# Loading the PSUM places of eight products by themselves, in the middle of the step before

### Which function is being tuned?

```python
in_idx  = kq_map[0] // KVOL        # kq_map[0] is src, KVOL = 125
kidx    = kq_map[0] % KVOL
out_idx = kq_map[1]                # dst
attn = jnp.einsum('phd,phd->ph', nq[out_idx], nk[in_idx] + npos[kidx])
msg  = attn[:, :, None] * v[in_idx]
out  = jax.ops.segment_sum(msg, out_idx, num_segments=N)
out  = out.reshape(N, C) @ Wo + bo
return out + x
```

### What was edited?

The load of the turn's 32 places is taken apart into loads of eight. The first eight are loaded at the turn's head; the eight of each later step are loaded between the fourth and the fifth product of the step before it. The products, their order and the waits stay.

```diff
-            def count_edges(i):
+            def ring_slots(q):
 
                 _, slots = nc.values_load_multi_w_load_instructions(
-                    slotE[0:1, bass.ds(i * TURN_A, TURN_A)], engines=(mybir.EngineType.PE,), min_val=0,
+                    slotE[0:1, bass.ds(q * STA, STA)], engines=(mybir.EngineType.PE,), min_val=0,
                     max_val=(RING - 1) * P,
                     skip_runtime_bounds_check_because="masked to the ring where the table is made")
+                return slots
+
+            def count_edges(i):
+
+                slots = ring_slots(i * AOPS)
                 for u in range(AOPS):
                     done(pe, "adj_oh", i * AOPS + u)
                     done(pe, "adj_out", i * AOPS + u - 2)
+                    here = slots
                     for r in range(STA):
+                        if r == STA // 2 and u + 1 < AOPS:
+                            slots = ring_slots(i * AOPS + u + 1)
                         e, j = divmod(r, GA)
-                        last = pe.matmul(flat[:, bass.ds(slots[u * STA + r], P)], ohA[u][:, 2 * e, :, j],
+                        last = pe.matmul(flat[:, bass.ds(here[r], P)], ohA[u][:, 2 * e, :, j],
                                          ohA[u][:, 2 * e + 1, :, j], start=False, stop=True, skip_group_check=True)
                     last.then_inc(S("adj_sum"), 1)
             groups(pe, count_edges)
```

### Where does the old version spend its time?

How to read it: one execution, slowest core, us unless ns; L and a number is a source line. 1 busy time by engine, 2 the same in 40 slices (tenths; PEclk the granted TensorE clock), 3 DMA queues, 4 the chain that set the end, 5 groups by cost and what they waited for, 6 DMA issues and landing times.

```text
span 1921.7 us, 63690 instructions
## 1 busy us (share of the span) xinstructions
PE 1480.9 (77%) x20546; PEld 1145.5 (60%) x20547; DVE 1293.2 (67%) x2789; ACT 392.0 (20%) x1103; POOL 789.0 (41%) x807
## 2 busy tenths in 40 slices
PE   4566669957777777777348884599999999999776
PEld 2344533245666666656336663578888888888623
DVE  7766655277877777778888876656666666666602
ACT  0255530011111111111221111122222222222200
POOL 0000000047777777777100000556666666666100
PEclk8655569978988989999769997799999999999987
DMA  1000024235554554555113330653333333333310
GB/s 32 4 0 0 0 90 179 90 69 107 115 111 111 110 113 108 114 109 113 35 30 102 103 101 22 244 162 83 83 85 84 85 85 84 83 84 83 127 22 11
DMA packets 207697, 162.11 MB, mean 84 GB/s; under 512 B 121634, under 2 KB 192683, under 8 KB 205614
## 3 DMA queue, kind: packets, MB, share of 16 engines
q1 hardware_dynamic: 143437, 78.44, 14.1%
q0 software_dynamic: 25344, 38.98, 10.1%
q10 hardware_dynamic: 38880, 44.25, 8.9%
HBM read 123.73 MB, written 36.87 MB: 84 GB/s over the span
## 4 chain that ended last, share of the span: by engine, by line
PE 51%; DMA 15%; DVE 14%; issue 9%; SPq 6%; POOL 3%; ACT 2%; ACTq 1%; DVEq 0%; POOLq 0%
PE ps L543 11%; PE ps L830 10%; DMA adj<-xl_table,idx 8%; PE ps L766 7%; PE ps L532 5%; SPq L305 5%; DMA xl_rows<-adj 4%; PE ps L656 3%; PE ps L640 3%; PE ps L852 3%; DVE low L1206 3%; PE ps L798 3%; POOL adj L476 3%; PE ps L666 2%; DMA low<-step_ids 1%
## 5 line engine op out<-in xcount | busy, mean ns | idle before, releaser
L476 POOL DMA_INDIRECT adj<-xl_table,idx x396 | 394.8, 997 | 520.7 <-DMA idx<-srcI 400.3
L476 POOL DMA_INDIRECT adj<-a_table,idx x396 | 389.8, 984 | 480.4 <-DMA a_table<-adj 289.4
L543 PEld LDWEIGHTS ps<-low,adj 128*128 128x128 bf16 x12768 | 460.8, 100 | 92.8 <-issue 59.2
L543 PE MATMUL ps<-low,adj 128*128 128x64 bf16 x12768 | 493.4, 197 | 25.2 <-issue 14.9
L1258 DVE TENSOR_TENSOR adj<-low,adj 128x512 bf16<-128x512 f16 x1072 | 423.7, 416 | 19.6 <-DMA low<-step_ids 19.5
L532 PE MATMUL ps<-low 128*128 x3192 | 421.1, 210 | 0.0
L532 PEld LDWEIGHTS ps<-low 128*128 128x128 bf16 x3192 | 293.3, 101 | 5.1
L830 PE MATMUL ps<-low 128*128 128x128 f32 x1056 | 256.1, 324 | 1.5 <-ACT low L993 1.4
L1457 DVE TENSOR_TENSOR low<-ps,adj 128x384 f32<-128x384 f32 x132 | 73.5, 557 | 197.5 <-PE ps L798 197.5
L830 PEld LDWEIGHTS ps<-low 128*128 128x128 f32 x1056 | 158.1, 189 | 26.8 <-issue 2.3
L640 PE MATMUL ps<-low 128*128 128x128 bf16 x768 | 108.9, 295 | 81.1 <-issue 59.5
(11 more groups left out here) (301 smaller groups left out, 1568.3 us busy)
## 6 DMA issues: line engine op xcount, KB each, us to landing
low<-step_ids ACTq DMA_DIRECT2D x270, 160.0 KB
xl_rows<-adj SPq DMA_DIRECT2D x132, 128.0 KB
adj<-xl_rows SPq DMA_DIRECT2D x132, 128.0 KB, 2.1
adjacency<-adj SPq DMA_DIRECT2D x8, 2048.0 KB, 7.5
adj<-adjacency SPq DMA_DIRECT2D x8, 2048.0 KB, 18.7
adj<-in_edge_attr_dram SPq DMA_DIRECT2D x540, 8.0 KB
adj<-xl_table,idx POOLq DMA_INDIRECT x396
adj<-a_table,idx POOLq DMA_INDIRECT x396
```

What stands on the lines that cost most here:

```text
L476: pool.indirect_dma_start(dst(r, j), None, table[:, :], bass.IndirectOffsetOnAxis(idx[u][:, r * G + j:r * G + j + 1], 0)) \
L543: last = pe.matmul(kv[s % SLOTS][:, 0:C], ohS[s % SLOTS][:, b, :], table(part, b), start=b == 0 and part == 0, stop=b == NB - 1 and part = ...
```

### What were the times without the change?

| | |
|---|---|
| median of three runs | 1930.43 us (1925.3 to 1932.55) |
| the profiled execution, its own time | 1923.48 us |
| its span in the profile | 1921.7 us |
| counts stage, L640's first and last product | 91.3 to 263.6 us |
| busy in 90 to 264.5 us (174.5 us): TensorE's products | 108.91 us |
| VectorE | 112.74 us |
| ScalarE | 98.85 us |
| granted TensorE clock, mean of that stretch | 0.53 of full speed |

### What happened to the run time?

Change in run time: +1.3%.

The kernel with the change took 1949.8 us (median of 4 runs, 1949.06 to 1952.19) beside 1927.87 us for the kernel before (4 runs, 1923.68 to 1932.55). The ratio is 1.0127, with a 95% interval of 1.0102 to 1.0152: 1.3% slower, about 22 us. The profiled execution took 1952.19 us, its span is 1950.4 us.

A forecast was written before the change was run, and what follows sets the result against it. TensorE's instruction stream was taken to bound the counts stage; 0.26 us of longer loads and 0.3 us around three more, likeliest 0.5 us a turn, over 24 turns add about 12 us: 1942 us, range 1924 to 1956 us.

The forecast's parts named there:

- What bounds the stage: Counts stage: TensorE's instruction stream sets the pace, 7.32 us a turn; VectorE and ScalarE are busy 113 and 99 of 174.5 us.
- Nothing hides a load in mid step: Middle of a counts-stage step: address sums start within about 0.1 us of weight loads, so products stop for nearly all its length.
- The load's own time: Counts-stage turn: four loads of eight at 0.597 us take 2.39 us against 2.13 for one of 32, 0.26 us more.
- the 0.1 us around a load: Address sum before each load and first use behind it: estimated 0.1 us, so 0.3 us a turn for three more loads.
- The likeliest sum: Added time for each of 24 counts-stage turns: 0.26 to 0.85 us, likeliest 0.5, about 12 us more in all.
- The strongest way to the other side: Counts stage: loads vanish behind products, ScalarE paces at 1.21 us a step, turn 4.9 us, kernel 1872 us; chance of faster 0.18.

### Why was the prediction right, and where its size was off?

**The main cause.** The change made the kernel 1.3% slower (1949.8 us against 1927.87 us, ratio 1.0127 [1.0102, 1.0152]) because it turned one register load of a turn into four, on an instruction stream of TensorE that runs less than 0.1 us ahead of the array and so has nothing in store for it while it loads. Each load stops the products for its whole length and about 0.18 us more: three new pauses of 0.76, 0.76 and 0.79 us came, and the one at the turn's head fell only from 2.91 to 1.38 us. That is 0.78 us more for a turn of 7.3 us, and the 768 products of the counts stage stretch over 191.6 us instead of 172.3 us.

**What bounds the stage was right.** The prediction said that TensorE's instruction stream sets the pace, and VectorE and ScalarE keep up with time to spare. With the stream relieved of seven of eight address sums, and all else as before, the kernel took 1880.57 us beside 1924.18 us (a step's eight products shared one place, the other seven were left out).

**Nothing hides a load in mid step: right, and shown.** The prediction read it from the address sums, which start no more than 0.1 us ahead of the weight loads that they serve. With the four loads moved to the heads of their own steps, a border's pause grew from 0.20 to 0.96 us, the same 0.76 us as in mid step, and the products stretched over 191.2 us: the position neither costs nor saves. Even the four products behind a load in mid step waited, though they do not need its places. The reason is the stream's missing lead. Where a step's eight products share a place, so that the stream makes one address sum for a step, a load began before the array had run out of products: 0.6 us before with one load of 32 at the head, and 0.2 to 0.4 us before with the changed kernel's three loads in mid step, whose pauses shrank from 0.77 us to between 0.25 and 0.40 us. The Trainium skill, in "Perfetto Trace Analysis", section "Sequencer Loop", says that a sequencer pushes engine instructions into a queue and runs control instructions itself. If a register load counts as one, which the page does not say, it need not stop the array as long as the queue holds something. By that rule the trace agrees in both cases: with products 0.2 to 0.6 us ahead part of the load was hidden, and with less than 0.1 us ahead nothing of it was. Whether it is the sum's 37 ns or another part of a product with an address of its own that eats the lead was not taken apart.

**The load's own time was right.** From a row of another stage the prediction took 0.597 us for eight places; they took 0.592 us. Four of them are 0.24 us more than the 2.133 us of the one load, where 0.26 us had been reckoned.

**The step that was off is the 0.1 us around a load.** It was estimated from the 37 ns address sums and the 0.20 us between steps, and measured 0.18 us (0.77 us of pause less 0.592 us of load), in which the load's own address sum alone is 51 ns. Three times a turn that is 0.54 us and not 0.3. The likeliest sum had been 0.5 us for a turn, 12 us in all; it came to 0.78 us, to 19.3 us over the stage, and to 22 us in the kernel, nearly twice the forecast. The range of 0.26 to 0.85 us held it, as did that of the time (1924 to 1956 us). The price by number bore this out: with two loads of sixteen the stage's products stretched by 6.9 us, with four of eight by 19.3 us.

**The strongest way to the other side did not come, but exists.** It was that the loads vanish behind products and ScalarE sets the pace at 1.21 us for a step, a turn of 4.9 us. That is nearly what the changed kernel does when a step's products share a place: 4.87 us for a turn and 1875.54 us for the kernel, though each load in mid step still shows a pause of 0.25 to 0.40 us. Its condition, a stream that runs ahead of the array, is not met where each product has a place of its own.

**What stays open.** The medians differ by 22 us and the counts stage by 19.3 us. The profiled executions differ by 9 us more, of which 6.4 us are 64 products of line 512 that found the clock at 1.2 GHz in the one and at 0.96 of 2.4 GHz on average in the other. Whether the change has a part in that is not shown: of the kernels that load places in mid step three met 1.2 GHz there and one the higher clock, in one execution each. Nor is the time behind the counts stage the same in every kernel: with the four loads at the heads of their steps the products stretched by 18.9 us and the median rose by 29 us, and with the changed kernel's loads and shared places they shrank by 57.0 us and the median fell by 48.6 us. So the counts stage leaves up to 10 us of a kernel's difference unexplained, and the last 3 us of the change are within that.

### What carries over to other kernels?

A register load in an instruction stream hides behind engine work only if the stream is ahead of its engine, and the trace tells: compare when the stream's own instructions start with when the engine instructions that they serve start. Where they start together, as here with less than 0.1 us between, fewer and longer loads are cheaper than many short ones, wherever they stand. To gain there, take work from the stream first (a shared address, which the real places do not allow, won 44 us here), and spread the loads only afterwards (another 15.8 us of the stage, 5 us of the kernel).

### What did the runs show of the hardware that had not been expected?

- A register load goes neither by its number of values nor by a straight line: one place took 0.305 us, four adjacent ones 0.335, eight 0.592, sixteen 1.104 and 32 2.133 us, but four places that stand eight apart took 0.994 us. From four adjacent values on that is about 0.26 us for every four more; one alone costs nearly what four do, and four apart about 0.25 us each. Other counts and distances were not tried.
- Three loads of a single place in a turn cost the kernel 36 us (1960.65 us beside 1924.33 us), more than the whole change.
- Eight products with one address sum let the stream run 0.6 us ahead; the same products with a sum each left it less than 0.1 us ahead, though the weight loads went at about the same pace (0.95 us for eight with a sum each, 3.65 us for 32 with shared ones).
